# The memory-cell layer of a fused four-layer kernel, with its gates laid out by rows and its normalisation done for two batches at a time

## What was changed

- Gates: the weights lie in a wide zero-padded tile, so that each batch's matmul (weights as the stationary side, 128 columns out of the wide tile) adds the gates of one batch into its own 4 + 4 rows of one bank: 64 rows of forget gates, 64 rows of input gates, tokens in columns. The two weight blocks that meet the context are added beforehand. The transposed context is read where it lies, and not copied batch by batch. Transposes go by pairs of batches.
- The log gates are summed by a scan, and the peaks are found by one scan of 64 rows for all batches and heads.
- The peaks go to a table in DRAM and come back by DMA, broadcast to 128 partitions, two batches (512 KB) per transfer, in a ring of three; the selection matmuls, the per-batch transposes and the staging copies are gone. Decays and floors are turned back by one transpose each.
- The values with their column of ones are laid out once for all batches by GpSimd.
- The second part is no longer a loop. The normalisation of the sums is done for two batches in one set of instructions; the squares go to ScalarE, and the product with the output weight to GpSimd.

Lines of the diff that only remove the functions shown above are left out.

```diff
+GATE_ROWS = B * NH3
+GATE_PAD = GATE_ROWS - NH3
+PEAK_RING = 3
+
+
...
 def gates_vector(dve, nc, m, s):
+
+    def norm(b):
         ge(dve, s("rstd_ready"), m.norms["mlstm"] + b + 1)
+        ge(dve, s("g3_xnT_psum"), b // 2 - 1)
+        t = dve.tensor_scalar(m.xn4[:, b % 4, :], m.x[:, b, :], m.mean[:, b, :], m.rstd[:, b, :],
+                              ALU.subtract, ALU.mult)
+        t.then_inc(s("g3_normed"), 1)
+
+    for b in range(B):
+        norm(b)
+    dve.wait_ge(s("g3_gated"), 1)
+    dve.tensor_scalar(m.gate_rows[:, :], m.pM[:, 0:T], m.gate_bias[:, 0:1], None, ALU.add).then_inc(s("g3_vector"), 1)
+    dve.drain()
+    forget, low, mag = m.gate_rows[0:GATE_ROWS, :], m.low[:, :], m.mag[:, :]
+    dve.scalar_tensor_tensor(mag, forget, -1.0, forget, ALU.mult, ALU.min).then_inc(s("g3_vector"), 1)
+    dve.tensor_scalar(low, forget, 0.0, None, ALU.min)
     dve.wait_ge(s("g3_log"), 1)
+    dve.drain()
+    dve.tensor_tensor(mag, low, m.log[:, :], ALU.subtract)
+    dve.drain()
+    dve.tensor_tensor_scan(m.cum[:, :], m.ones[0:GATE_ROWS, 0:T], mag, 0.0, ALU.mult, ALU.add)
+    dve.drain()
+    dve.wait_ge(s("g3_moved"), 1)
+    dve.tensor_tensor(m.decay_rows[:, :], m.pO_bank[0:GATE_ROWS, 0:T], m.cum[:, :], ALU.subtract).then_inc(s("g3_vector"), 1)
+    dve.drain()
+    dve.tensor_tensor_scan(low, m.decay_rows[:, :], m.decay_rows[:, :], NEG, ALU.max, ALU.max)
+    dve.drain()
+    dve.tensor_scalar(m.minus_peak[:, :], low, -1.0, None, ALU.mult).then_inc(s("g3_vector"), 1)
+    dve.scalar_tensor_tensor(m.minus_max[:, :], low, -1.0, m.cum[:, :], ALU.mult, ALU.subtract)\
+       .then_inc(s("g3_vector"), 1)
 
 def gates_tensor(pe, nc, m, s):
+    def gate(part, b, rhs):
+        at = GATE_PAD - NH3 * b
+        return pe.matmul(m.pM[:, 0:T], m.gate_wide[:, part, at:at + T], rhs, start=part == 1 and b == 0,
+                         stop=part == 0 and b == B - 1)
+
+    def transposes(p):
+        ge(pe, s("g3_normed"), 2 * p + 2)
+        ge(pe, s("g3_kept"), p - 1)
+        for i in range(2):
+            t = pe.transpose(m.pX[p % 2][:, 0, T * i:T * i + T], m.xn4[:, (2 * p + i) % 4, :], m.ident[:, :])
+        t.then_inc(s("g3_xnT_psum"), 1)
+
+    def gates_of_pair(p):
+        ge(pe, s("g3_kept"), p + 1)
+        for b in (2 * p, 2 * p + 1):
+            t = gate(0, b, m.xnT_all[:, b, :])
+        if p == B // 2 - 1:
+            t.then_inc(s("g3_gated"), 1)
+
+    for b in range(B):
+        gate(1, b, m.ctxT[:, b, :])
+    for p in range(B // 2 + 1):
+        if p < B // 2:
+            transposes(p)
+        if p > 0:
+            gates_of_pair(p - 1)
+    pe.wait_ge(s("g3_vector"), 1)
+    pe.matmul(m.pO_bank[0:GATE_ROWS, 0:T], m.ident[:, GATE_ROWS:2 * GATE_ROWS], m.gate_rows[:, :], start=True, stop=True)\
+      .then_inc(s("g3_moved"), 1)
+
+def decays_tensor(pe, nc, m, s):
+    pe.wait_ge(s("g3_vector"), 3)
+    pe.transpose(m.pS[:, 0, 0:GATE_ROWS], m.decay_rows[:, :], m.ident[0:GATE_ROWS, 0:GATE_ROWS]).then_inc(s("g3_turned"), 1)
+    pe.wait_ge(s("g3_vector"), 5)
+    pe.transpose(m.pS[:, 1, 0:GATE_ROWS], m.minus_max[:, :], m.ident[0:GATE_ROWS, 0:GATE_ROWS]).then_inc(s("g3_turned"), 1)
 
 def gates_scalar(act, nc, m, s):
+    def kept(p):
+        ge(act, s("g3_xnT_psum"), p + 1)
+        act.activation(m.xnT_all[:, 2 * p:2 * p + 2, :].rearrange("d b t -> d (b t)"), m.pX[p % 2][:, 0, 0:2 * T],
+                       ACT.Copy).then_inc(s("g3_kept"), 1)
+
+    for p in range(B // 2):
+        kept(p)
+    act.wait_ge(s("g3_vector"), 2)
+    act.activation(m.log[:, :], m.mag[:, :], ACT.Exp)
     act.drain()
+    act.activation(m.log[:, :], m.log[:, :], ACT.Ln, bias=m.ones[0:GATE_ROWS, 0:1]).then_inc(s("g3_log"), 1)
+    act.wait_ge(s("g3_turned"), 1)
+    act.activation(m.decay[:, :], m.pS[:, 0, 0:GATE_ROWS], ACT.Copy)
+    act.wait_ge(s("g3_turned"), 2)
+    act.activation(m.floor[:, :], m.pS[:, 1, 0:GATE_ROWS], ACT.Exp).then_inc(s("m3_floor"), 1)
+    act.drain()
+
+def peaks_sync(sp, nc, m, s):
+
+    sp.wait_ge(s("g3_vector"), 4)
+    sp.dma_start(m.peak_rows.rearrange("(r t) -> r t", t=T), m.minus_peak[:, :]).then_inc(s("peaks_stored"), 16)
+    sp.wait_ge(s("peaks_stored"), 16)
+    size = 2 * NH3 * T
+    for p in range(B // 2):
+        ge(sp, s("m3_exped"), 2 * (p - PEAK_RING + 1))
+        r = PEAK_RING + p % PEAK_RING
+        sp.dma_start(m.peaks[:, p % PEAK_RING, :],
+                     m.peak_rows[size * p:size * p + size].rearrange("(a n) -> a n", a=1).to_broadcast([T, size]))\
+          .then_inc(s(f"loaded{r}"), 16)
 
 def mlstm_vector(dve, nc, m, s):
+    n = m.n8
+    wide = lambda a: a.unsqueeze(2).to_broadcast([T, 2 * NH3, DH3])
+    by_head = lambda a: a.rearrange("t (g d) -> t g d", d=DH3)
+
+    def sums(p):
+        return m.out_bank[1 - p % 2][:, 0:2 * NH3 * (DH3 + 1)].rearrange("t (g d) -> t g d", d=DH3 + 1)
+
+    def weigh(b):
         ge(dve, s("m3_products"), b + 1)
         ge(dve, s("m3_decays_masked"), b + 1)
         ge(dve, s("m3_weighted"), b - 1)
+        j = b % 2
+        dve.scalar_tensor_tensor(m.cmat[:, j, :, :], m.pX_banks[:, :, 0:T], DH3 ** -0.5, m.dmat[:, j, :, :],
+                                 ALU.mult, ALU.mult).then_inc(s("m3_taken"), 1)
+
+    def normalise(p):
+        ge(dve, s("m3_weighted"), 2 * p + 2)
+        if p == 0:
+            dve.wait_ge(s("m3_floor"), 1)
+        ge(dve, s("m3_scaled"), p - 1)
+        size = sums(p)[:, :, DH3]
+        dve.scalar_tensor_tensor(n[:, 5, :], size, -1.0, m.floor[:, 8 * p:8 * p + 8], ALU.mult, ALU.max)
+        dve.drain()
+        dve.tensor_tensor(n[:, 0, :], size, n[:, 5, :], ALU.max)
+        dve.drain()
+        dve.tensor_scalar(n[:, 1, :], n[:, 0, :], 1e-6, None, ALU.add)
+        dve.drain()
+        dve.reciprocal(n[:, 2, :], n[:, 1, :])
+        dve.drain()
+        dve.tensor_tensor(by_head(m.h3[:, :]), sums(p)[:, :, 0:DH3], wide(n[:, 2, :]), ALU.mult).then_inc(s("m3_normalised"), 1)
+        dve.drain()
+        dve.tensor_reduce(n[:, 3, :], by_head(m.h3[:, :]), AX.X, ALU.add)
+        dve.drain()
+        dve.scalar_tensor_tensor(by_head(m.c3[:, p % 2, :]), wide(n[:, 3, :]), -1.0 / DH3, by_head(m.h3[:, :]),
+                                 ALU.mult, ALU.add).then_inc(s("m3_centred"), 1)
+
+    def variance_sums(p):
+        ge(dve, s("m3_squared"), p + 1)
+        dve.tensor_reduce(n[:, 4, :], by_head(m.q3[:, :]), AX.X, ALU.add)
+
+    def variance(p):
+        dve.tensor_scalar(m.head_var[:, p % 2, :], n[:, 4, :], 1.0 / DH3, 1e-6, ALU.mult, ALU.add)\
+           .then_inc(s("m3_head_var"), 1)
+
+    def rescale(p):
+        ge(dve, s("m3_scaled"), p + 1)
+        dve.tensor_tensor(by_head(m.o3[:, :]), by_head(m.w3[:, p % 2, :]), wide(m.head_rstd[:, p % 2, :]), ALU.mult)
+
+    def residual(p):
+        x = m.x[:, 2 * p:2 * p + 2, :].rearrange("t b d -> t (b d)")
+        dve.tensor_tensor(x, x, m.o3[:, :], ALU.add)
+
+    def moments(p):
+        for i in range(2):
+            dve.bn_stats(m.bn_pair[:, i, :], m.x[:, 2 * p + i, :])
+
+    def gathered_moments(p):
+        for i in range(2):
+            dve.bn_aggr(m.moments[:, 2 * p + i, :], m.bn_pair[:, i, :])
+
+    def row_variances(p):
+        dve.tensor_scalar(m.var[:, 2 * p:2 * p + 2, 0], m.moments[:, 2 * p:2 * p + 2, 1], LN_EPS, None, ALU.add)\
+           .then_inc(s("m3_stats_ready"), 1)
+
+    pairs = B // 2
+    for p in range(-1, pairs + 1):
+        this, last = 0 <= p < pairs, 0 <= p - 1 < pairs
+        if this:
+            normalise(p)
+        if 2 * p + 2 < B:
+            weigh(2 * p + 2)
+        if this:
+            variance_sums(p)
+        if last:
+            rescale(p - 1)
+        if 2 * p + 3 < B:
+            weigh(2 * p + 3)
+        dve.drain()
+        if this:
+            variance(p)
+        if last:
+            for part in (residual, moments, gathered_moments):
+                part(p - 1)
+                dve.drain()
+            row_variances(p - 1)
 
 def mlstm_tensor(pe, nc, m, s):
+    def products(b):
+        ge(pe, s("m3_taken"), b)
         for h in range(NH3):
+            rows = slice(DH3 * h, DH3 * h + DH3)
+            t = pe.matmul(m.pX_banks[:, h, 0:T], m.ctxT[rows, b, :], m.xnT_all[rows, b, :],
                           start=True, stop=True)
         t.then_inc(s("m3_products"), 1)
 
+    def weighted(b):
+        p, i = b // 2, b % 2
         ge(pe, s("m3_taken"), b + 1)
+        ge(pe, s("m3_normalised"), p - 1)
         for h in range(NH3):
+            at = (DH3 + 1) * (NH3 * i + h)
+            t = pe.matmul(m.out_bank[1 - p % 2][:, at:at + DH3 + 1], m.cmat[:, i, h, :], m.v33[:, b, h, :],
                           start=True, stop=True)
         t.then_inc(s("m3_weighted"), 1)
 
+    pe.wait_ge(s("m3_values"), 1)
+    products(0)
+    decays_tensor(pe, nc, m, s)
+    for p in range(B // 2):
+        products(2 * p + 1)
+        weighted(2 * p)
+        weighted(2 * p + 1)
+        if 2 * p + 2 < B:
+            products(2 * p + 2)
 
 def mlstm_scalar(act, nc, m, s):
```

(140 more changed lines are left out.)

99 lines of the change are left out of this document (13 added, 86 removed).

## The program it belongs to

```python
def _mlstm_forward(q, k, v, ig_kernel, ig_bias, fg_kernel, fg_bias, outnorm_weight):   # B=16, S=128, E=128, 4 heads of 32
    gate_input = jnp.concatenate([q, k, v], axis=-1)
    igate = gate_input @ ig_kernel + ig_bias
    fgate = gate_input @ fg_kernel + fg_bias
    ...
    log_fg = jax.nn.log_sigmoid(fg)
    cums = jnp.concatenate([jnp.zeros((B, NH, 1), log_fg.dtype), jnp.cumsum(log_fg, axis=-1)], axis=-1)
    fg_mat = cums[..., :, None] - cums[..., None, :]
    mask = jnp.tril(jnp.ones((S + 1, S + 1), bool))
    fg_mat = jnp.where(mask, fg_mat, -jnp.inf)[..., 1:, 1:]
    log_D = fg_mat + ig[..., None, :]
    max_log_D = jnp.max(log_D, axis=-1, keepdims=True)
    D = jnp.exp(log_D - max_log_D)
    qk = jnp.einsum('bnsd,bntd->bnst', qh, kh) / jnp.sqrt(jnp.float32(DH))
    C = qk * D
    normalizer = jnp.maximum(jnp.abs(C.sum(-1, keepdims=True)), jnp.exp(-max_log_D))
    h = jnp.einsum('bnst,bntd->bnsd', C / (normalizer + EPS_BACKEND), vh)
    h = h.transpose(0, 2, 1, 3)
    mean = h.mean(-1, keepdims=True)
    var = h.var(-1, keepdims=True)
    hn = (h - mean) * jax.lax.rsqrt(var + NORM_EPS) * outnorm_weight
    return hn.reshape(B, S, E)
...
x = x + _L3_xattn_ref(_layernorm(x, axis=-1), ctx_1024, ctx_1024, ...)   # q = normed x, k = v = context
x = x + _L3_ffn_ref(_layernorm(x, axis=-1), ...)
```

## Where the time went without the edit

| | us |
|---|---|
| median of 3 runs | 1297.08 |
| range of the runs | 1291.15 to 1302.81 |
| the profiled execution's own time | 1284.93 |
| its span | 1283.2 |
| gates part in it, first normalisation to the decays | 971.8 to 999.8 |
| batch pipeline in it, to the last moments | 999.9 to 1109.8 |
| next layer's part begins | 1110.6 |

### Its profile

One profiled execution on the slowest core, in us unless ns is written; L12 is line 12 of the kernel. 1 busy time (PEld: TensorE's weight loads), 2 busy tenths in 40 slices (PEclk: granted clock), 3 DMA queues, 4 the chain that ended last, 5 costly groups with the idle time before them and its releaser, 6 DMA issues.

```text
span 1283.2 us, 29067 instructions
## 1 busy us (share of the span) xinstructions
PE 833.3 (65%) x10959; PEld 602.6 (47%) x10959; DVE 779.4 (61%) x2326; ACT 415.3 (32%) x918; POOL 389.7 (30%) x421
## 2 busy tenths in 40 slices
PE   2877777515771799888935578887467677580313
PEld 1555555402331677777723356776237566320001
DVE  2677767674453355645338647887683588668564
ACT  1333332102221343444216524343474433250000
POOL 2222221105776225520052187881010133200000
PEclk9997877656865589999866559999665555595655
DMA  7910000004654111000010000000000000000001
GB/s 197 321 65 10 10 14 10 9 17 114 197 149 132 53 35 36 20 3 3 3 66 1 0 1 3 3 2 3 0 1 1 1 0 0 1 0 0 1 0 33
DMA packets 37149, 48.62 MB, mean 38 GB/s; under 512 B 5494, under 2 KB 27096, under 8 KB 37020
## 3 DMA queue, kind: packets, MB, share of 16 engines
q1 hardware_dynamic: 33162, 40.25, 10.1%
q0 software_dynamic: 2560, 6.30, 1.6%
q10 hardware_dynamic: 1298, 0.32, 0.1%
HBM read 33.22 MB, written 13.63 MB: 37 GB/s over the span
## 4 chain that ended last, share of the span: by engine, by line
PE 37%; DVE 29%; issue 10%; DVEq 8%; ACT 7%; DMA 3%; POOLq 2%; POOL 2%; ACTq 0%; PEldq 0%; PEld 0%; SPq 0%
PE pX L259 8%; PE pO L332 7%; DVE mx L538 4%; PE pS L1239 2%; PE pS L242 2%; DVE region L1272 2%; DVE region L1270 2%; ACT probs L433 2%; DVE amax L813 2%; PE pX L279 2%; PE pO L959 1%; DMA region<-token_rows,e_token 1%; PE pS L231 1%; PE pS L1088 1%; ACT region L412 1%
## 5 line engine op out<-in xcount | busy, mean ns | idle before, releaser
L538 DVE TENSOR_REDUCE mx<-pS 128x8 f32<-128x1024 f32 (+1 forms) x128 | 139.4, 1089 | 138.3 <-PE pS L242 91.4
L620 POOL TENSOR_TENSOR rstd<-var,minus_half 128x1 f32<-128x1 f32 (+1 forms) x96 | 54.2, 566 | 334.5 <-DVE var L616 273.6
L433 ACT ACTIVATE probs<-pX 128x1024 f32<-128x1024 f32 x96 | 98.3, 1024 | 118.9 <-PE pX L279 118.6
L259 PE MATMUL pX<-qT,region 32*128 32x128 f32 x1024 | 81.9, 302 | 19.9 <-ACT probs L433 19.6
L247 PE MATMUL pS<-keys,qT 32*128 32x128 f32 x1024 | 90.6, 325 | 0.0
L259 PE MATMUL pX<-qT,keys 32*128 32x128 f32 x1024 | 87.8, 317 | 3.8 <-ACT probs L433 3.6
L259 PEld LDWEIGHTS pX<-qT,keys 32*128 32x128 f32 x1024 | 74.0, 217 | 27.2 <-issue 24.5
L259 PEld LDWEIGHTS pX<-qT,region 32*128 32x128 f32 x1024 | 69.4, 204 | 30.9 <-issue 28.1
L247 PEld LDWEIGHTS pS<-keys,qT 32*128 32x128 f32 x1024 | 76.5, 223 | 2.7 <-issue 2.7
L638 POOL TENSOR_SCALAR_AFFINE_SELECT probs<-probs 128x1024 f32<-128x1024 f32 x32 | 35.0, 1095 | 127.9 <-ACT probs L433 127.9
L242 PE MATMUL pS<-region,qT 32*128 32x192 f32 x512 | 67.2, 385 | 5.0 <-DVE mx L538 2.8
(11 more groups left out here) (389 smaller groups left out, 2204.1 us busy)
## 6 DMA issues: line engine op xcount, KB each, us to landing
region<-experts_dram SPq DMA_DIRECT2D x32, 320.0 KB, 3.5
token_results<-zeros SPq DMA_DIRECT2D x1, 8192.0 KB
region<-token_results SPq DMA_DIRECT2D x16, 512.0 KB, 3.3
token_rows<-region SPq DMA_DIRECT2D x16, 128.0 KB, 1.7
process_w<-processT_dram SPq DMA_DIRECT2D x1, 2048.0 KB
out_dram<-x SPq DMA_DIRECT2D x1, 1024.0 KB, 5.1
x<-x_dram SPq DMA_DIRECT2D x1, 768.0 KB, 9.0
ctxT<-ctxT_dram SPq DMA_DIRECT2D x1, 768.0 KB, 10.9
```

What stands on the lines that cost most here:

```text
L259: pe.matmul(out, k, m.qT[at, p % 2, b % 2, :], start=j == 0 and i < 3, stop=False)
L433: act.activation(out, m.pE[:, :, :], ACT.Exp, scale=scale).then_inc(L.sem("exp_done"), 1)
L538: dve.tensor_reduce(out, src, AX.X, ALU.max).then_inc(L.sem("maxed"), 1)
L620: pool.tensor_tensor(m.rstd[:, b, :], m.var[:, b, :], m.minus_half[:, 0:1], ALU.pow).then_inc(ready, 1)
```

## A guess before measuring

The prediction took the pipeline to be bound by a ring of waits between VectorE and TensorE, neither full. Saving 34 us on pairs less 7 for start and tail gave 27 of 1297 us; it predicted 1269 us, range 1252 to 1287.

## On the chip

Faster: a run takes 3.1% less time than it did.

The changed kernel took 1251.93 us (median of 4 runs, 1246.18 to 1255.7), the kernel before 1294.12 us beside it (4 runs, 1286.6 to 1302.81). The ratio is 0.9692, with a 95% interval of 0.9643 to 0.9741. The profiled execution of the changed kernel took 1248.85 us, its span is 1247.1 us, and its mean granted clock 0.741.

A forecast was written before the change was run, and what follows sets the result against it.

The forecast's parts named there:

- The step as a ring of decays, scan and selection matmuls: Batch pipeline: each 6.2 us step is decays, VectorE's scan and selection matmuls waiting for each other; the change removes this.
- A pair in 8.2 us in place of 12.4, 34 us saved: Batch pipeline: two batches take about 8.2 us against 12.4, so 8 pairs save some 34 us.
- VectorE would wait 1 to 1.5 us a pair for the weighted sums: Batch pipeline: TensorE's weighted sums follow the batch's weighing and may leave VectorE waiting 1 to 1.5 us.
- Its own stream, forecast at 6.8 us a pair: Batch pipeline: VectorE's normalising, two weighings, adding and moments take about 6.8 us a pair.
- The gates part as even, 21 against 22 us: Gates part: 32 wide matmuls and 16 transposes at half clock take some 21 us against 22, saving little.
- Start and tail give back 7 us: Batch pipeline: its start and unhidden tail give back about 7 us of the saving.
- The way through DRAM: Before the first exponential: peaks are stored and loaded back, a 5 to 6 us round trip, partly beside other work.
- The way to a slower kernel, pairs of 11 us and a lower clock behind: Pipeline and feed-forward phase: low clock behind, pairs of 11 us, 1300 us in all; slower by over 1% had chance 0.04.

## Review

### Why the prediction of 1269 us had the direction right and the gain too small

The forecast was 1269 us, a saving of 27 to 28 us, with a range of 1252 to 1287. Measured were 1251.93 against 1294.12 us, a ratio of 0.9692 (0.9643 to 0.9741) and 42.2 us: faster, as said, with a time at the range's lower edge (0.07 us under it; the ratio on the 1297.08 us that the forecast started from gives 1257 us). The wide range helped: the mechanism given for the pipeline was wrong, and the gates part's gain was put at nearly nothing.

**The main cause.** The layer's batch pipeline was bound by the length of VectorE's in-order instruction stream, and the change cut that stream from 23 instructions a batch to 9 (counted in the program), and the drains with them. Before, VectorE waited for other engines in only 6.8 of the steady part's 90.9 us. In the profile a batch of the steady part went from 6.06 to 3.92 us, and this stretch from 90.9 to 54.9. The number that shows the cause comes from a version of the changed kernel that normalises batch by batch and spreads the peaks by matmuls again, at 4.53 us a batch. There, putting only the squares and the product with the output weight, with their drains, back on VectorE lengthened the steady stretch by 9.7 us and the kernel by 10.75 us, while TensorE's work stayed at 62 us. The second cause is the gates part, 28.0 to 16.6 us, about half of it through the turned matmuls and the clock that rose with them.

The layer's 45.4 us come apart along the versions that were run: 5.4 for writing the loops out (6.06 to 5.72 us a batch), 10.6 for the gates part, 9.0 for one scan over all batches and the smaller savings that came with it, 11.5 for moving the squares and the weight product to ScalarE and GpSimd (0.8 of it are a difference in the gates part, between two profiles of the same code), and 8.9 for working by pairs together with the peaks' way through DRAM. The 9.0 are what is left between two versions that differ in many places, and were not taken apart further. VectorE's busy time fell by 11.0 us between them (72.22 to 61.22 in 15 batches), which fits the same cause, but that is argued and not shown by an experiment.

Point by point:

- **The step as a ring of decays, scan and selection matmuls: wrong.** The prediction read TensorE's 17.1 us of waiting for the negated peaks as a ring through both engines. VectorE was late with the peaks because it worked through its stream: in the same 90.9 us it waited 6.8 us in all. With the selection matmuls put back alone, the kernel took 1258.35 us and the layer 6.2 us more than in the changed kernel; with them and the batch-by-batch normalisation both put back, a batch took 4.53 us, not the 5.7 to 6.1 of before. The selection matmuls had mostly fitted into TensorE's idle time. The rest of the ring, the scan of each batch and the transpose of its decays, was not put back, so the evidence against a ring through these is the waits alone.
- **A pair in 8.2 us in place of 12.4, 34 us saved: right in size.** It took 7.84 against 12.1 (two times 6.06). The forecast that VectorE would wait 1 to 1.5 us a pair for the weighted sums was near, too: it waited 11.0 us in 7 pairs, 1.6 each, and 0.3 more a pair for the products. Its own stream, forecast at 6.8 us a pair, took 6.0 with its drains, and TensorE's work 5.1 against 5.4. So the size came from adding up what stays per pair, from rows, and not from the ring; two small errors partly cancel in it. The steady part and the tail saved 35.8 us. The changed kernel is bound in another way than the old one: the pair's normalisation, the next weighing, the products and the eight weighted sums run one after the other.
- **The gates part as even, 21 against 22 us: this is the term that was mis-sized most.** It was costed at half clock on both sides. From the first matmul to the last of the gates it took 23.4 us before and 11.6 after, where the forecast had 22 and 21; the whole part, with the chain behind its loop, took 28.0 us before and 16.6 after. The granted clock stayed at 0.50 (the 1.2 GHz level) all through it before, with TensorE recorded busy 23.49 of 28.00 us. After, it rose to 1.00 (2.4 GHz) behind about 3 us of back-to-back matmuls of 128 columns. In the changed kernel with only the form turned back (128 columns of weights, 8 moving columns) TensorE was recorded busy 15.89 of 16.00 us, the clock stayed at 0.50, and the part took 22.8 us, 0.9 of it for a copy and a transpose that this version adds. The Trainium skill, in "TensorE: Matmul & The Clock Gate", Part 1, says that the gate goes by how busy the engine has been of late. The trace agrees for the 128-column matmuls; for the 8-column ones the engine is recorded as busy and the clock does not rise, so here the measurement decides: a busy row alone does not foretell the high clock.
- **Start and tail give back 7 us: too much by 5.** The start, up to the first normalisation, went from 11.2 to 13.0 us and the tail from 8.6 to 8.8. The way through DRAM was sized well: 6.0 us from the negated peaks at 996.14 us to the first exponential at 1002.19. But the kernel before had a serial start too, and with selection matmuls in place of DRAM the start took the same 13.0 us. What lengthened it is the pair: with the normalisation put back to single batches, and the peaks still through DRAM, the start took 11.3 us and the tail 6.5.
- **The sum.** Forecast: 34 - 7 = 27. Measured in the layer: 11.4 for the gates, 36.0 for the steady part, less 1.8 and 0.2 for start and tail, 45.4 us. The phases outside the layer differ by 9.3 us between the two profiles with unchanged code, and the medians by 42.2.
- **The way to a slower kernel, pairs of 11 us and a lower clock behind: did not occur.** The phase behind the layer took 174.0 us against 172.7, at a mean clock of 0.63 against 0.64.

On VectorE's stream the Trainium skill says in "VectorE: DVE Perf Modes", Rules for kernel authors: "Minimize op *count*, not sems". The trace agrees: most operations on 4 or 8 columns took 0.14 to 0.20 us (two groups of them 0.30 and 0.52), one on 128 columns 0.29, one on 256 columns 0.425. Two batches in one operation on 128 columns each cost 0.425 in place of 0.58 us.

### What to carry to other kernels

Before a wait is called a ring, look at whether the releasing engine waits too: if it does not, its instruction stream is the bound, and the cure is fewer instructions on it or the same ones on an idle engine, not a faster partner. Changes that shorten two different engines' streams do not add up: each hides behind the other, so undo them one at a time and together. Here, counted from the version that had neither, the way through DRAM alone made a batch of the steady part 0.27 us shorter, working by pairs alone 0.22, and both 0.61. Where a stretch of matmuls moves few columns, it is worth trying them with the wide side moving: here this brought the high clock with it (0.50 to 0.91 over the gates part).
